# Four orders changed in a four-layer graph kernel: the far graph's shift, the sums of the last tiles and of the extra tile, and the second copy of turned sums

## The diff under test

Four places in the order of VectorE's and ScalarE's programs change; no instruction is added or removed, and the orders of TensorE, GpSimd and SyncE are the same. First, `next_shift` for both halves of the far graph goes from step 3 to step 5 of the third layer. Second, the sum of tile 5 leaves step 7 of the third layer; the sums of tiles 5, 6 and 7 now stand behind head 1 (one) and head 2 (two) of the fourth layer, in place of step 7, the place before head 1 and the place behind head 1. Third, the sum of the extra tile goes from the end of the third layer to the place before head 1. Fourth, the second copy to `agg_t` on ScalarE goes from in front of the ramps of head 5 to a place behind three of them.

```diff
@@ ScalarE @@
                 for head in range(1, HEADS):
-                    ramps(b, 1, head, range(0 if head > 1 else 3, T))
-                    if has_next and head in AGG_COPY:
-                        next_turn(b + 1, AGG_COPY.index(head))
+                    if has_next and head == AGG_COPY[1] + 1:
+                        ramps(b, 1, head, range(0, 3))
+                        next_turn(b + 1, 1)
+                        ramps(b, 1, head, range(3, T))
+                    else:
+                        ramps(b, 1, head, range(0 if head > 1 else 3, T))
+                    if has_next and head == AGG_COPY[0]:
+                        next_turn(b + 1, 0)
@@ VectorE @@
-                    if has_far and t == 3:
+                    if has_far and t == 5:
                         for f in range(2):
                             next_shift(b + 2, f)
                     if t == 4 and has_next:
                         list_over(b + 1, 1 - parity)
-                    if t in (4, 7):
+                    if t == 4:
                         run_sum()
...
                 run_first(2)
-                if has_next:
-                    reduce_over(b + 1, nxt)
                 node_ends(b, 1)
...
                 split_last(b, 1, 1)
-                run_sum()
+                if has_next:
+                    reduce_over(b + 1, nxt)
                 for head in range(HEADS):
...
-                    if head == 1:
+                    for _ in range((0, 1, 2)[head] if head < 3 else 0):
                         run_sum()
```

## The computation

```python
h = maximum(layernorm(x), 0); x = x + L0(adj, h)   # max over the first 25 neighbours, then a linear map
h = maximum(layernorm(x), 0); x = x + L1(h, adj)   # graph attention, one head
h = maximum(layernorm(x), 0); x = x + L2(h, adj)   # q k^T attention, leaky relu, masked softmax
h = maximum(layernorm(x), 0); x = x + L3(h, adj)   # graph attention, eight heads of 16
```

## The kernel as it stood

| | us |
|---|---|
| median of 3 runs (1928.13 to 1929.5) | 1929.06 |
| the profiled execution | 1928.75 |
| its span, first to last instruction | 1926.7 |
| PE busy in the span | 1354.8 (70%) |
| DVE busy | 1382.4 (72%) |
| ACT busy | 1194.5 (62%) |
| POOL busy | 999.0 (52%) |
| mean granted clock of TensorE | 0.891 |

### Profiler output for the unedited kernel

One profiled execution on the slowest core, in us unless ns is written; L12 is line 12 of the kernel. 1 busy time (PEld: TensorE's weight loads), 2 busy tenths in 40 slices (PEclk: granted clock), 3 DMA queues, 4 the chain that ended last, 5 costly groups with the idle time before them and its releaser, 6 DMA issues.

```text
span 1926.7 us, 35420 instructions
## 1 busy us (share of the span) xinstructions
PE 1354.8 (70%) x12963; PEld 1049.7 (54%) x12995; DVE 1382.4 (72%) x4078; ACT 1194.5 (62%) x1609; POOL 999.0 (52%) x961
## 2 busy tenths in 40 slices
PE   0002677796769687796769687796769788877875
PEld 0001466576557566576557566576557566665654
DVE  5622576888678786888678786888678875883476
ACT  3100446885669746885669746885669745983686
POOL 2777747636575447636575447636575457300000
PEclk9999888897889789897889789897889799897988
DMA  4524234213251134214252134214251114100000
GB/s 156 157 51 52 49 87 72 75 22 102 47 105 40 42 84 73 76 22 102 47 105 40 42 84 71 78 22 102 47 105 40 30 46 53 23 13 1 1 1 12
DMA packets 73912, 114.56 MB, mean 59 GB/s; under 512 B 16723, under 2 KB 50646, under 8 KB 73686
## 3 DMA queue, kind: packets, MB, share of 16 engines
q0 software_dynamic: 29696, 60.88, 18.9%
q1 hardware_dynamic: 43990, 50.95, 8.0%
HBM read 103.37 MB, written 8.39 MB: 58 GB/s over the span
## 4 chain that ended last, share of the span: by engine, by line
PE 46%; DVE 20%; ACT 18%; issue 10%; POOL 4%; DMA 0%; SPq 0%; DVEq 0%; POOLq 0%; ACTq 0%; another core or an unknown queue 0%
PE ps_a L991 8%; PE ps_e L843 7%; ACT pos L606 6%; PE ps_m L954 5%; PE ps_m L979 4%; PE ps_e L924 4%; POOL gathered L430 4%; PE ps_a L908 3%; ACT vp_sb L592 3%; DVE best_in L1099 3%; PE ps_a L943 3%; ACT h L533 3%; DVE gathered L1202 2%; PE ps_a L854 2%; PE ps_a L828 1%
## 5 line engine op out<-in xcount | busy, mean ns | idle before, releaser
L430 POOL DMA_INDIRECT gathered<-feature_table,idx x832 | 866.4, 1041 | 446.4 <-issue 246.5
L606 ACT ACTIVATE pos<-ps_e,big_dst 128x1024 bf16<-128x1024 f32 x552 | 565.4, 1198 | 18.1 <-DVE pos L1323 12.7
L1315 DVE TENSOR_TENSOR pos<-pos,mask_t 128x1024 bf16<-128x1024 bf16 x512 | 330.6, 689 | 23.5 <-ACT pos L606 22.8
L908 PE MATMUL ps_a<-vp_sb,pos 128*128 128x129 bf16 x3072 | 210.2, 234 | 63.8 <-DVE pos L1336 45.0
L424 POOL TENSOR_TENSOR all_out<-all_out,recip 128x1024 f32<-128x1024 f32 x8 | 15.5, 1935 | 432.6 <-DVE recip L1413 432.6
L908 PEld LDWEIGHTS ps_a<-vp_sb,pos 128*128 128x128 bf16 x3072 | 193.9, 104 | 81.8 <-DVE pos L1336 60.9
L991 PEld LDWEIGHTS ps_a<-vp_sb,pos 128*128 128x128 bf16 x4096 | 215.3, 104 | 30.9 <-DVE pos L1315 17.3
L991 PE MATMUL ps_a<-vp_sb,pos 128*128 128x102 bf16 x4096 | 230.5, 220 | 0.0
L1202 DVE TENSOR_TENSOR gathered<-gathered 128x128 f32<-128x128 f32 (+2 forms) x256 | 128.3, 522 | 58.2 <-DMA gathered<-feature_table,idx 53.8
L954 PE MATMUL ps_m<-pos 128*128 128x128 f32 x1024 | 139.9, 295 | 8.5 <-DVE xres L1377 8.5
L1362 DVE CUSTOM_DVE_ANT_0 pos<-ps_e,pos 128x1024 f32<-128x1024 f32 x64 | 78.0, 1219 | 91.0 <-ACT pos L673 85.5
(11 more groups left out here) (175 smaller groups left out, 2253.7 us busy)
## 6 DMA issues: line engine op xcount, KB each, us to landing
adj_sb<-in_adj SPq DMA_DIRECT2D x32, 1024.0 KB, 9.9
gathered<-feature_table,idx POOLq DMA_INDIRECT x832
xin<-in_x SPq DMA_DIRECT2D x8, 512.0 KB, 5.4
x<-in_x SPq DMA_DIRECT2D x8, 512.0 KB, 4.2
feature_table<-h SPq DMA_DIRECT2D x8, 512.0 KB, 6.3
out_x<-xres SPq DMA_DIRECT2D x8, 512.0 KB
over_rows<-feature_table,over_idx POOLq DMA_INDIRECT x96, 4.8
w_sb<-in_w SPq DMA_DIRECT2D x1, 128.0 KB
```

Source lines behind the costliest of these rows:

```text
L430: pool.indirect_dma_start(out=out, out_offset=None, in_=tables[parity], in_offset=bass.IndirectOffsetOnAxis(ap=index, axis=0)).then_inc(do ...
L606: act.activation(pos[:, head % 2, j, :], wide_e[head % 2 if g else 1], ACT.Relu, bias=big_dst[:, j, head:head + 1], scale=STEEP).then_inc( ...
L908: last = pe.matmul(o, pos[:, part, j, rows(t)], vp[0][:, j, 0, k, part * W:part * W + W], start=(n == 0), stop=(n == 3 * T - 1))
L1315: dve.tensor_tensor(here, here, mask_t[:, j, :], ALU.min).then_inc(pos_ready, 1)
```

## Forecast, written ahead of the run

VectorE's in-order queue bounds it: the shift's wait for n_rstd stands ahead of tile 4's maximum. 3.86 + 1.63 = 5.49 us in six graphs is 32.9, other terms about nothing: 1928.75 - 32.9 = 1895.9, 1896 against the median; range 1885 to 1907.

## Timing with the edit

New time over old: 0.9825, so faster.

| | before | after |
|---|---|---|
| median, us (lowest to highest, 4 runs each) | 1928.60 (1927.83 to 1929.50) | 1894.03 (1890.15 to 1903.03) |
| ratio, 95% interval | 1 | 0.9825 [0.9809, 0.9841] |
| profiled execution, its span, us | 1928.75, 1926.7 | 1892.08, 1889.9 |
| mean granted clock | 0.891 | 0.899 |

What follows compares the result with a forecast made beforehand.

Steps and rivals of the forecast that it cites:

- What bounds it: Third layer: VectorE waits 4.70 us for ScalarE's n_rstd ahead of tile 4's row maximum; ScalarE and TensorE then stand too.
- The shift to step 5: Third layer: 3.86 us of ScalarE's idle time plus 1.63 us of clock, 5.49 us in each of six graphs, 32.9 us.
- the second piece: Third layer, TensorE at 760 to 765: another slow piece, transposes of 1.86 us and products of 2.87 us.
- Tile 5's sum out of step 7, "0": Third layer, VectorE: removing about 2.4 us gives only slack, as 0.34 us of waiting for TensorE follows; worth 0.
- rival (b): Third layer: more clock, the other slow piece runs full too, 1.69 us more, 43.1 us in all, 1885.7; chance 0.10.
- Extra tile's sum out of the layer's end: Third layer's end, VectorE: removing about 2.2 us gives only slack, as 0.42 us of waiting follows; worth 0.
- Two sums behind head 2: Fourth layer, VectorE: 4.72 us of new work ahead of agg_t against 4.56 us of cover; 0.2 us a graph exposed.
- cover of 4.56: Fourth layer: agg_t done at 815.06, needed by TensorE at 819.62, leaving 4.56 us for the sums.
- Rival (d): Fourth layer: agg_t holds TensorE 4.72 us plus a 1.63 us slow stretch, 44.5 us over seven graphs, 1940; chance 0.06.
- GpSimd's cover: Fourth layer: gathers start about 15 us later; the closing division's wait of 29.26 us leaves 14, so covered.
- The second copy, 0: Fourth layer, ScalarE: three ramps start some 1.4 us earlier but TensorE has no gap; worth 0, bounds 0 and -1.4.
- the fixed places that the prediction took as agreeing: Slow clock stretches at a few fixed places of each graph, taken to agree with a monitor running free of the program.

Runs made afterwards that it cites:

- e2: Changed kernel with the far graph's shift put back into step 3 of the third layer, sums and second copy still moved: 1929.17 us, ratio 1.0.
- e1: Kernel before with only the far graph's shift moved from step 3 to step 5 of the third layer: 1905.81 us, ratio 0.9882.
- f3: Changed kernel with tile 5's sum back in step 7 of the third layer, one sum behind each of heads 1 and 2: 1898.20 us, 0.9841.
- f2: Changed kernel with the extra tile's sum back at the third layer's end; one sum before head 1, one behind head 1, one behind head 2: 1885.92 us.
- f4: e3 with the second copy back in front of the ramps of head 5: 1888.39 us, ratio 0.9789.
- f1: Changed kernel with the second copy back in front of the ramps of head 5: 1894.35 us, ratio 0.9817.
- e4: Changed kernel with the shift in step 4 of the third layer in place of step 5: 1895.67 us, ratio 0.983.
- e3: Changed kernel with one sum behind each of heads 1, 2 and 3, in place of one and two behind heads 1 and 2: 1888.04 us, 0.9794.

## Review

### Why the prediction was right, and where it was not

The time (1896 for 1894.03) and the direction held. Step by step, one term was mis-sized by about 12 us and its error was covered by others.

- **What bounds it: right.** The stop sat in VectorE's queue: e2, which leaves it there, gains nothing, and taking it away alone brings 23.4 of the 34.6 us.
- **The shift to step 5: the walk held, the sum only together with the moved sum.** ScalarE's 3.86 us of idle time are zero, the clock of the stretch went from 0.66 to 1.00, products to next scores is 2.24 us (2.23 forecast), ScalarE's wait 1.25 (1.1 forecast). In two of the six graphs of the changed kernel the third layer is about 5.6 us shorter (51.92 to 46.34 in graph 3), against 5.49; there the second piece is still slow (transposes of 1.83 us at 951.73 in graph 3). Done alone, though, the shift gave 23.4 us in place of 32.9.
- **Tile 5's sum out of step 7, "0": this step failed.** The prediction read 0.34 us of waiting behind the sum as a proof that it was free, and held that both ends move together. TensorE's second slow piece was what made VectorE wait there. It ran at full level in e1 too (1.09 and 1.95 in the third graph), VectorE was then behind, and the sum stood on the path: 12.3 us by f3 against f2. Where the second piece stays slow, as in graphs 1 and 3 of f3, the sum is as free as the prediction had it. The prediction named the condition (TensorE that much earlier) and, in rival (b), the event that fulfils it, and did not put the two together.
- **Extra tile's sum out of the layer's end: 0 was right to within some 2 us**, by f2, for the place it left. The 0.42 us of waiting had become 2.53, and what f2 loses there it loses to rows that come late.
- **Two sums behind head 2: 0.2 us exposed was too little.** It is 1.06 to 1.14 in graphs 0, 1, 2 and 4: TensorE waiting for agg_t, one of the signs that the prediction named for being wrong. The cover of 4.56 was counted on a head 1 that ran slow: its 48 and 24 products took 3.31 and 2.35 us before and take 2.36 and 1.73 now, so TensorE comes 1.57 us earlier. In graphs 3 and 5, where head 1 is still slow, there is no such wait. Between graphs alike in the clock the heads are 1.4 us longer with the wait (58.33 in graph 0 against 56.95 in f3). Rival (d) had the mechanism; its price needed far more exposure. GpSimd's cover came out at 11.96 for 14. Head 1 in the kernel before:

```profile
804.08 3.31 PE L991 MATMUL ps_a<-vp_sb,pos 128*128 128x102 bf16 x48
807.18 2.35 PE L979 MATMUL ps_m<-vp_sb,mask_t 128*128 128x136 bf16 x24
```

- **The second copy, 0: right**, by f4 and, with more scatter, f1.
- **The clock: rival (b) came in the third layer.** In three of six graphs that layer is 7.24 us shorter (51.92 to 44.68; (b) had 7.18), in graph 0 it is 8.21 (52.89 to 44.68), and 41.1 in all for 43.1. The heads gave 4.2 back, through the wait for agg_t and the slow products of head 6 (graphs 1, 2 and 4), and 2.7 more went elsewhere. TensorE: Matmul & The Clock Gate, a page of the Trainium skill, Part 1, has the monitor run free of the program; the rows agree so far that the slow 3.94 us stand in head 6 of some graphs of one kernel and in head 3 of another, behind the same instructions. But the fixed places that the prediction took as agreeing (0.66 at 743 to 748) are no sign of it, and the changed kernel, e4 and f1, profiled in one execution each, have the slow head 6 in the same graphs (heads of 59.8 to 59.9 us in graphs 1, 2 and 4).

That 1896 lies so near to 1894.03 is in part luck: the clock gave more than was taken in the third layer and took some back in the fourth, and a sum put at zero carried a third of the gain.

What stays open: why a slow stretch falls into head 1, 3 or 6. Most fourth layers hold one, some of e1's and f3's none (56.95 us from the first sum of a head to the last) or two (60.15); the profiles don't show what places it. Nor was it followed where e2's 6.8 us are lost between the graphs.

### What to carry to other kernels

A short wait of an engine for another behind a piece of work shows that the work is free at this pace only; when another edit makes the awaited engine faster, walk the place again at the new pace, slow clock included. An edit can be worth nothing alone and a third of the gain beside another, so one alone and all but one should both be measured. Work moved into a stretch that TensorE fills was free here when it was spread, one piece behind each head, and not when two pieces stood in a row ahead of a result that TensorE needs. What fits into a wait (the extra tile's sum, under 2.53 us) can as well stay there, as long as its data come in time.

### What was not expected of the hardware

A slow stretch needed no idle time just ahead of it here: the 48 products of head 6 (828.94) take 3.94 us in place of 2.33 behind 4.0 us of TensorE's fp32 linear map and 0.6 us of bf16 products without a gap, and the granted clock of 826 to 834 is 0.79 between the two levels of 1.2 and 2.4 GHz. The changed kernel is also less even from run to run: its runs lie 12.9 us apart (1.7 before), and the mean granted clock goes with them: 0.898 and 0.899 in the two fastest (1890.15 and 1892.08), 0.895 at 1895.98, 0.892 in the slowest (1903.03). f1 shows the same from 0.903 (1886.61) to 0.892 (1901.68). The versions without the pair (f2, e3, f4) spread over 5.1, 5.2 and 3.5 us. As each kernel has one profiled execution, no row shows where the slow stretches of its slower runs lie.
